# Cross-attention: k projected two heads ahead, its squares summed as two rounded parts

### What does this kernel compute?

```python
def rmsnorm(x, g, eps=EPS):
    var = jnp.mean(jnp.square(x), axis=-1, keepdims=True)
    return x * jax.lax.rsqrt(var + eps) * g
...
q = (hidden_states @ Wq).reshape(B, Sq, H, D)
k = (encoder_hidden_states @ Wk).reshape(B, Skv, H, D)
v = (encoder_hidden_states @ Wv).reshape(B, Skv, H, D)
q = rmsnorm(q, gq)
k = rmsnorm(k, gk)
scores = jnp.einsum('bqhd,bkhd->bhqk', q, k) * scale
attn = jax.nn.softmax(scores, axis=-1)
out = jnp.einsum('bhqk,bkhd->bqhd', attn, v)
return out.reshape(B, Sq, H * D) @ Wo
```

### What was edited?

k of a head is projected two heads ahead, in b = 3. The order of pieces is now 4, 5 in b = 0; 2, 3 in b = 1; 6, 7 in b = 2; 0, 1 (of the head after the next) in b = 3. ScalarE writes the square twice, once in float32 and once rounded; GpSimd subtracts to get the remainder; TensorE sums both parts by two rounded passes for each half. kg has a second buffer. The start follows the same order, and GpSimd rounds the projection weights a head earlier.

```diff
-        kg = s.sb("kg", [P, N])
+        ksq2 = s.sb("ksq2", [P, 2, N], F32R)
+        ones_r = s.sb("ones_r", [P, P], F32R)
+        kg = s.sb("kg", [P, 2, N])
...
-        pieces = [(0, 1), (2, 3), (4, 5), (6, 7)]
+        order = (0, 1, 4, 5, 2, 3, 6, 7)
+        at = {piece: n for n, piece in enumerate(order)}
+        pieces = [(1, 4, 5), (1, 2, 3), (1, 6, 7), (2, 0, 1)]
+
+        def pieces_of(h, b, last):
+            ahead, *pair = pieces[b]
+            return [(h + ahead, ahead, piece) for piece in pair if last is None or h + ahead <= last]
...
                 elif piece < 4:
-                    pe.wait_ge(read_v, 5 * g + piece - 1)
-                    ins = MM(bank, c.ones[:, :], ksq[:, half(h)], start=True, stop=True)
+                    pe.wait_ge(read_v, 5 * g + nth[4 + h])
+                    pe.wait_ge(ksq_ready, 2 * g + h + 1)
+                    for part in range(2):
+                        ins = MM(bank, ones_r[:, :], ksq2[:, part, half(h)], start=(part == 0), stop=(part == 1))
                 elif piece < 6:
-                    pe.wait_ge(read_a, 8 * g + piece - 1)
+                    pe.wait_ge(read_v, 5 * g + nth[h])
                     for kt in range(KD):
                         ins = three_passes(nc, bank, lambda i: wqk2[:, r, i, kt, :], lambda i: xt[:, i, kt, half(h)],
                                     first=(kt == 0), last=(kt == KD - 1))
                 elif piece == 6:
-                    pe.wait_ge(read_v, 5 * g + nth[4])
-                    pe.wait_ge(read_a, 8 * g + 6)
+                    pe.wait_ge(read_a, 8 * g + at[2] + 1)
                     for t in range(NT):
                         ins = MM(c.bank[:, P0, t:t + 1], qsq[:, t * P:(t + 1) * P], c.ones[:, 0:1], start=True, stop=True)
...
-                    if not last:
-                        for piece in pieces[b]:
-                            project(h + 1, 1 - r, next_trip, piece)
+                    for g, ahead, piece in pieces_of(h, b, last):
+                        project(g, (r + ahead) % 2, next_trip, piece)
...
+            ln.wait_parts(pe)
+            for piece in order[2:]:
                 project(0, 0, 0, piece)
-            ln.wait_parts(pe)
-            for piece in range(4, 8):
-                project(0, 0, 0, piece)
+            for piece in range(2):
+                project(1, 1, 0, piece)
             head(0, 0, 0, first=True)
...
                 if piece < 2:
-                    nc.scalar.activation(ksq[:, half(h)], bank, ACT.Square).then_inc(read_a, 1)
+                    nc.scalar.activation(ksq[:, half(h)], bank, ACT.Square)
+                    nc.scalar.activation(ksq2[:, 0, half(h)], bank, ACT.Square).then_inc(read_a, 1)
...
             for piece in range(2):
                 piece_work(0, 0, piece)
             ln.scalar_parts(nc, a, c, xt)
-            for piece in range(2, 4):
+            for piece in order[2:]:
                 piece_work(0, 0, piece)
-            for piece in range(4, 8):
-                piece_work(0, 0, piece)
+            for piece in range(2):
+                piece_work(1, 1, piece)
...
+            def split_squares(g):
+
+                for h in range(NH):
+                    pool.wait_ge(read_a, 8 * g + at[h] + 1)
+                    TT(ksq2[:, 1, half(h)], ksq[:, half(h)], ksq2[:, 0, half(h)].bitcast(F32), ALU.subtract).then_inc(ksq_ready, 1)
+
             split_qk(0, 0, 0)
             split_qk(1, 1, 0)
+            pool.wait_ge(ksq_rounded, 1)
+            split_squares(0)
             norm_k(0, 0)
+            split_squares(1)
             pool.wait_ge(rows_rounded, 1)
             TT(rows2[:, 1, :, :], ctx_rows[:, :, :], rows2[:, 0, :, :].bitcast(F32), ALU.subtract).then_inc(rows_split, 1)
+            split_qk(2, 0, 1)
             norm_k(1, 1)
-            with pool.Fori(1, HEADS // 2) as i:
-                for r in range(2):
-                    split_qk(2 * i + r, r, i)
-                    norm_k(2 * i + r, r)
+            with pool.Fori(1, HEADS // 2 - 1) as i:
+                split_squares(2 * i)
+                split_qk(2 * i + 1, 1, i)
+                norm_k(2 * i, 0)
+                split_squares(2 * i + 1)
+                split_qk(2 * i + 2, 0, i + 1)
+                norm_k(2 * i + 1, 1)
+            split_squares(HEADS - 2)
+            split_qk(HEADS - 1, 1, HEADS // 2 - 1)
+            norm_k(HEADS - 2, 0)
+            split_squares(HEADS - 1)
+            norm_k(HEADS - 1, 1)
...
                 if piece < 2:
-                    wait(ve, k_multiplied, 2 * g + h - 1)
-                    ins = nc.vector.tensor_scalar(kg[:, half(h)], bank, gg[:, 0:1], None, ALU.mult)
+                    wait(ve, k_multiplied, 2 * (g - 2) + h + 1)
+                    ins = nc.vector.tensor_scalar(kg[:, r, half(h)], bank, gg[:, 0:1], None, ALU.mult)
...
-            for piece in range(4):
+            for piece in range(2):
                 piece_work(0, 0, piece)
             ln.vector_parts(nc, ve, c, xt)
-            for piece in range(4, 8):
+            for piece in order[2:]:
                 piece_work(0, 0, piece)
+            for piece in range(2):
+                piece_work(1, 1, piece)
```

More of the change, by code:

```diff
@@ L1824, in attn1_stage @@
         turned_split, mixed_split, added = s.sem("turned_split"), s.sem("mixed_split"), s.sem("added")
+        ksq_rounded, ksq_ready = s.sem("ksq_rounded"), s.sem("ksq_ready")
         k_multiplied, k_rounded = s.sem("k_multiplied"), s.sem("k_rounded")
@@ L1879, in project @@
                 else:
-                    pe.wait_ge(read_v, 5 * g + nth[5])
+                    pe.wait_ge(read_a, 8 * g + at[3] + 1)
                     pe.wait_ge(wo_in[r], 16 * (trip + 1))
@@ L1921, in output, with head @@
                 ins.then_inc(out_in_psum, 1)
-            def head(h, r, next_trip, first=False, last=False):
+            def head(h, r, next_trip, first=False, last=None):
                 for b in range(B):
@@ L1955, in _ @@
                 head(2 * i + 1, 1, i + 1)
-            head(HEADS - 2, 0, HEADS // 2 - 1)
-            head(HEADS - 1, 1, None, last=True)
+            head(HEADS - 2, 0, HEADS // 2 - 1, last=HEADS - 1)
+            head(HEADS - 1, 1, None, last=HEADS - 1)
             n = 4 * HEADS
@@ L1972, in piece_work @@
             def piece_work(g, r, piece):
-                a.wait_ge(projected, 8 * g + piece + 1)
+                a.wait_ge(projected, 8 * g + at[piece] + 1)
                 h = piece % 2
@@ L2016, in round_mixed, with head @@
                 nc.scalar.copy(mixed[:, b % 2, 0, :], c.bank[:, M0, 0:L]).then_inc(mixed_rounded, 1)
-            def head(h, r, first=False, last=False):
+            def head(h, r, first=False, last=None):
                 for b in range(B):
@@ L2025, in head @@
                     exps(n, b, r)
-                    if not last:
-                        for piece in pieces[b]:
-                            piece_work(h + 1, 1 - r, piece)
+                    for g, ahead, piece in pieces_of(h, b, last):
+                        piece_work(g, (r + ahead) % 2, piece)
+            nc.scalar.copy(ones_r[:, :], c.ones[:, :]).then_inc(ksq_rounded, 1)
             for piece in range(2):
@@ L2043, in _ @@
                 head(2 * i + 1, 1)
-            head(HEADS - 2, 0)
-            head(HEADS - 1, 1, last=True)
+            head(HEADS - 2, 0, last=HEADS - 1)
+            head(HEADS - 1, 1, last=HEADS - 1)
             n = 4 * HEADS
@@ L2069, in norm_k @@
                 for h in range(NH):
-                    pool.wait_ge(read_a, 8 * g + 3 + h)
+                    pool.wait_ge(read_a, 8 * g + at[2 + h] + 1)
                     pool.wait_ge(read_v, 5 * g + 1 + h)
                     wait(pool, scored, 4 * (g - 1))
-                    TT(k[:, r, 0, half(h)], kg[:, half(h)], rk[:, half(h)], ALU.mult).then_inc(k_rounded, 1)
+                    TT(k[:, r, 0, half(h)], kg[:, r, half(h)], rk[:, half(h)], ALU.mult).then_inc(k_rounded, 1)
                     pool.wait_ge(k_rounded, 2 * g + h + 1)
-                    TT(rk[:, half(h)], kg[:, half(h)], rk[:, half(h)], ALU.mult).then_inc(k_multiplied, 1)
+                    TT(rk[:, half(h)], kg[:, r, half(h)], rk[:, half(h)], ALU.mult).then_inc(k_multiplied, 1)
                     pool.wait_ge(k_multiplied, 2 * g + h + 1)
                     TT(k[:, r, 1, half(h)], rk[:, half(h)], k[:, r, 0, half(h)].bitcast(F32), ALU.subtract).then_inc(k_ready, 1)
+            def split_squares(g):
+                for h in range(NH):
+                    pool.wait_ge(read_a, 8 * g + at[h] + 1)
+                    TT(ksq2[:, 1, half(h)], ksq[:, half(h)], ksq2[:, 0, half(h)].bitcast(F32), ALU.subtract).then_inc(ksq_ready, 1)
             split_qk(0, 0, 0)
             split_qk(1, 1, 0)
+            pool.wait_ge(ksq_rounded, 1)
+            split_squares(0)
             norm_k(0, 0)
+            split_squares(1)
             pool.wait_ge(rows_rounded, 1)
```

(9 more changed lines are left out.)

### Where does the old version spend its time?

One profiled execution on the slowest core, in us unless ns is written; L12 is line 12 of the kernel. 1 busy time (PEld: TensorE's weight loads), 2 busy tenths in 40 slices (PEclk: granted clock), 3 DMA queues, 4 the chain that ended last, 5 costly groups with the idle time before them and its releaser, 6 DMA issues. The chain is left out here.

```text
span 1164.1 us, 16461 instructions
## 1 busy us (share of the span) xinstructions
PE 892.9 (77%) x4956; PEld 649.2 (56%) x4956; DVE 875.1 (75%) x1510; ACT 610.6 (52%) x1219; POOL 517.8 (44%) x408
## 2 busy tenths in 40 slices
PE   6567757999996999999999975777777625784745
PEld 2122226887785888989889842444444413463523
DVE  6998986788866688887888878898788245466665
ACT  6545525322344687787777746445444222554445
POOL 0775732454443554645546212256666510553022
PEclk9678996999998899999999985799999856886857
DMA  4000016011101000000000030145555420000001
GB/s 108 1 1 0 1 31 225 28 45 36 36 18 46 28 15 28 24 17 27 14 27 14 2 122 1 34 97 115 110 123 122 98 54 1 1 1 6 0 1 37
DMA packets 39540, 49.24 MB, mean 42 GB/s; under 512 B 7665, under 2 KB 32129, under 8 KB 38753
## 3 DMA queue, kind: packets, MB, share of 16 engines
q1 hardware_dynamic: 33344, 39.71, 11.3%
q0 software_dynamic: 6144, 8.92, 4.7%
HBM read 40.87 MB, written 7.75 MB: 42 GB/s over the span
## 5 line engine op out<-in xcount | busy, mean ns | idle before, releaser
L590 POOL TENSOR_TENSOR ssm_dbu<-ssm_du,ssm_b_sb 128x1024 f32<-128x1024 f32 x31 | 74.1, 2390 | 56.2 <-DVE ssm_du L694 29.0
L2073 POOL TENSOR_TENSOR attn_k<-attn_kg,attn_rk 128x512 fp32r<-128x512 f32 x32 | 41.2, 1289 | 128.2 <-ACT attn_rk L1983 112.1
L1602 DVE TENSOR_TENSOR_SCAN mix_state<-bank,mix_dbu 128x1024 f32<-128x1024 f32 x32 | 73.2, 2287 | 20.5 <-POOL mix_dbu L1509 16.2
L280 PE MATMUL bank<-moe_xt,moe_w1s 128*128 128x512 f32 x288 | 76.0, 415 | 7.8 <-ACT moe_act L867 7.8
L1521 POOL DMA_INDIRECT sum_rows<-mix_y,mix_row x32 | 51.1, 1597 | 65.2 <-ACT mix_y L1430 51.0
L894 ACT CAST moe_hid<-moe_scaled 128x512 fp32r<-128x512 f32 x48 | 28.4, 619 | 97.8 <-DVE moe_scaled L1010 97.8
L655 DVE TENSOR_TENSOR_SCAN ssm_state<-bank,ssm_dbu 128x1024 f32<-128x1024 f32 x32 | 73.1, 2284 | 7.2 <-ACT bank L523 4.5
L2003 ACT ACTIVATE attn_probs<-bank,attn_shift,attn_rq 128x256 f32<-128x256 f32 x128 | 71.5, 566 | 4.9 <-DVE attn_shift L2122 4.6
L280 PEld LDWEIGHTS bank<-moe_w2s,moe_hid 128*128 128x128 f32 x576 | 72.2, 192 | 1.9
L280 PE MATMUL bank<-moe_w2s,moe_hid 128*128 128x256 f32 x576 | 72.8, 283 | 0.0
L423 PE MATMUL bank<-ssm_prod,ident 128*128 128x512 f32 x128 | 71.5, 689 | 0.0
(11 more groups left out here) (396 smaller groups left out, 2513.6 us busy)
## 6 DMA issues: line engine op xcount, KB each, us to landing
mix_gu<-in_gu SPq DMA_DIRECT2D x32, 256.0 KB, 3.4
moe_w<-in_w SPq DMA_DIRECT2D x24, 256.0 KB, 2.6
attn_wqkv<-in_wqkv SPq DMA_DIRECT2D x16, 256.0 KB, 2.7
mix_down<-in_down SPq DMA_DIRECT2D x32, 128.0 KB, 2.0
moe_wraw<-in_up SPq DMA_DIRECT2D x2, 1024.0 KB, 12.6
moe_wraw<-in_down SPq DMA_DIRECT2D x2, 1024.0 KB, 14.4
attn_wo<-in_wo SPq DMA_DIRECT2D x16, 128.0 KB, 2.5
X<-in_x SPq DMA_DIRECT2D x2, 512.0 KB, 5.4
```

Source lines behind the costliest of these rows:

```text
L280: ins = nc.tensor.matmul(out, x(i), y(j), start=not into and first and n == 0, stop=into or (last and n == len(terms) - 1), skip_group_che ...
L590: nc.gpsimd.tensor_tensor(dbu[:, r, :, :], du[:, :, columns(h)], b_sb[:, r, :].unsqueeze(1).to_broadcast([P, 2, HALF]), ALU.mult).then_inc ...
L1602: nc.vector.tensor_tensor_scan(flat(state[:, n % 2, :, :]), flat(c.bank[:, DECAY:DECAY + 2, :]), flat(dbu[:, n % 2, :, :]), 0.0, ALU.mult, ...
```

### How fast was the old version?

| what | value |
| --- | --- |
| time, median of 3 (lowest to highest) | 1167.84 us (1166.89 to 1168.08) |
| profiled execution: time, span | 1166.06 us, 1164.1 us |
| mean granted TensorE clock | 0.871 |
| busy in 480 to 516 us (36 us): PE, VectorE, ScalarE, GpSimd | 36.00, 29.24, 28.61, 19.34 us |
| granted clock in 480 to 516 us, in 372 to 390 us | 1.00, 0.81 |
| starts of scores, b = 0, 1, 2, 3 and the next head's b = 0 | 492.86, 496.83, 501.10, 506.44, 511.22 us |
| first scores of head 0, of head 15 | 383.38, 658.10 us |

### What did the forecast say?

TensorE set the pace before; after the change it would wait for k's chain through GpSimd. 1167.8 us plus 7 us for the heads and 5.5 us for the start gave 1180.3 us; forecast 1180 us, range 1171 to 1187.

### Did it help?

Change in run time: +1.5%.

The changed kernel takes 1183.03 us (median of 4 runs, 1181.55 to 1193.58); the kernel before took 1167.96 us. The ratio is 1.0148, 95% interval 1.0088 to 1.0208: slower by about 15 us, against a forecast of 1180 us (1171 to 1187).

What follows compares the result with a forecast made beforehand.

Steps and rivals of the forecast that it cites:

- the chain to k: Cross-attention heads: Ln, Exp and GpSimd stay about 13.45 us from b = 1 scores; TensorE's cover falls from 14.39 to 12.2 us.
- The saving on TensorE: Sums of k's squares: four float32 records hold TensorE about 1.7 us a head; the rounded form should take 0.86 us.
- The start: Cross-attention start: sums of squares follow q's projection and split, so GpSimd's first k multiply moves from 375.31 to near 381 us, about +5.5 us.
- The heads: Cross-attention heads: TensorE waits for k about 1.2 us each; period 18.8 us, +0.45 us, 15 times, about +7 us.
- The sum 5.34 + 13.45 us: Forecast head period: 5.34 us for b = 0 plus 13.45 us from b = 1 scores to k's end, 18.8 us.
- ScalarE gains about 1 us and GpSimd 2.6 us a head, both with room: Added work for the squares in each cross-attention head: both engines were said to have room for it.
- TensorE's own pace in b = 1: TensorE's step from b = 1 scores to b = 2 scores: 3.4 us, within 3.4 + 4.8 + 4.0 = 12.2 us.
- The way to the faster side: Chain from b = 1 scores to k under 12.2 us by earlier Ln; saves 0.85 us a head, about 1161 us; faster 0.09.

### Why was the prediction right, and where its reasons were short?

The kernel went from 1167.96 to 1183.03 us; 1180 us was forecast, with 1171 to 1187 as the range.

**Main cause: the chain to k has less TensorE work to hide behind.** TensorE goes through a head in four steps, b = 0 to 3, each from one batch's scores to the next's. The forecast said that after the scores of b = 1 the chain (Ln and Exp on ScalarE, then six GpSimd operations, 8.0 us) needs about 13.45 us, while the new order and the cheaper sums leave TensorE only 12.2 us of work up to the next head's first scores, where it had 14.39 us. This is what happened: TensorE waits for GpSimd's last operation up to 1.0 us a head, and the time from the b = 1 scores to the next head's is 13.4 to 13.8 us. Two runs show it. With the new order alone, plain float32 sums and none of the added work, the kernel took 1178.8 us against 1167.9, ratio 1.0091 (1.0060 to 1.0122), and in every one of heads 3 to 12 the scores start 0.13 us after GpSimd ends; the step of b = 3, which holds the wait, takes 4.28 us, where it takes 3.95 us with the chain shortened. And with the remainder of the squares left out, leaving two of the chain's six operations out as well took the kernel from 1181.6 to 1171.7 us and a middle head (the mean of heads 3 to 12 of 0 to 15) from 18.77 to 18.33 us: the wait for k was gone. The order makes about 11 us, where the whole change made 14 us on the same chip; in its profiled execution the start was 5.9 us longer than before and the 15 heads 6.6 us (18.75 against 18.31 us each).

**The saving on TensorE was real, and was swallowed.** The forecast had 0.86 us a head from rounded passes. With the passes alone in the old order (the squares' remainder left out) the kernel took 1162.8 us against 1167.9, ratio 0.9961, with a head 0.35 us shorter. In the new order the same passes gave nothing: with TensorE's sums cheap and no remainder on GpSimd, a head took 18.75 us, as with the float32 sums. The step of b = 1 fell from 4.28 to 3.49 us and the step of b = 3, which holds the wait for k, rose from 4.28 to 5.08 us.

**The start: right in kind, +5.5 us forecast, +5.3 us in one profiled execution and +7.4 us in the other.** The sums of k's squares now follow q's projection and splitting, so from the stage's first matmul to the first scores it takes 21.07 us and not 15.77 us. When the changed kernel was run again it took 23.14 us, with q's first projection at 4.40 us (granted clock 0.66) and not 3.01 us (1.00). That the first profile came within 0.2 us of the forecast is in part luck.

**The heads: the direction right, the size too small, +7 us forecast and +11.4 us measured.** A head was put at 18.8 us, 0.45 us more than before, fifteen times. Two things were larger.

Head 0 went from 17.7 to 20.5 us, +2.8 us, and took 20.5 us again when the kernel was run a second time. The forecast gave it the same 0.45 us as the others. With the order alone it took 19.05 us, so about half of its loss goes with the added work; the shift of b = 0 lasts 2.23 us there beside GpSimd's 128 x 1024 subtraction, and 0.16 us before. What each part of head 0's loss is due to was not isolated.

The middle heads went from 18.36 to 19.05 us, +0.69 us. The sum 5.34 + 13.45 us had the chain right, which mostly ends 13.4 to 13.5 us after the b = 1 scores, but b = 0 takes 5.41 us, and the 0.13 to 0.24 us from GpSimd's end to the scores had no term.

The step that failed is "ScalarE gains about 1 us and GpSimd 2.6 us a head, both with room", which put the added work at nothing. For ScalarE it held: with the second square kept and the remainder of the squares left out, a middle head took 18.77 us, as with neither. For GpSimd it did not: the remainder costs 0.28 us a middle head. Room in the busy time is not room on the path. The remainder takes GpSimd for 2.53 us at the beginning of b = 0 and pushes the rounding of the projection weights under the shift of b = 0; that shift (the scaled maximum that ScalarE's exponentials wait for), 128 x 2 elements and both inputs in SBUF, then lasts 0.98 us instead of 0.16 us and ends with GpSimd's instruction (506.63 and 506.61 us). The exponentials, the copies of q and the split of q are late, and ScalarE reaches the Ln of the chain later: GpSimd mostly began k 5.4 to 5.6 us after the b = 1 scores, and 5.24 us when the remainder was left out and the shift lasted 0.16 us. That took a head from 19.07 to 18.75 us. That this is near the 18.8 us forecast is a compensation: the chain then ends 13.22 us after the b = 1 scores, 0.23 us earlier than forecast, and the hand-over to TensorE and b = 0 take back 0.2 us. The Trainium skill, page "SBUF — State Buffer", section "Who interferes with whom", says that a VectorE instruction with two SBUF inputs contends with a GpSimd instruction that reads SBUF, and that the second to issue is blocked until the first ends; the trace agrees in both durations and ends. No run here took only the overlap away and kept the work, so the share of the overlap in these 0.3 us is read from the rows and not isolated.

**TensorE's own pace in b = 1 was put too low, and this was hidden.** The forecast had 3.4 us for that step. In the changed kernel it is mostly 3.9 to 4.1 us, as TensorE's output product waits for its input, mixed, from VectorE, and it costs nothing there, since it only shortens the wait for k that follows. It does show where the chain is not the limit: with the passes alone in the old order b = 1 took 3.95 us, and more than half of the 0.86 us was lost. It is also why the wait for k was 0.7 to 1.0 us and not the 1.2 us forecast.

**The chain was not the only limit.** The forecast treated the wait for k as the whole loss in the heads. With the chain 2.7 us shorter and all else as changed, the kernel took 1182.3 us, no better than 1181.8 us on the same chip: the wait for k went and TensorE waited as long for VectorE and ScalarE in b = 0 and b = 1. With the remainder of the squares left out as well it took 1171.7 us and a head 18.32 us. What is left over the 17.96 us of the old order with cheap passes is in b = 1. It goes with kg (k times its gains), which waits for ScalarE's second square (11.0 us in 420 to 640 us). That square was not taken away by itself, nor was q's work moved back, so this last share stays open.

**The way to the faster side did not come.** It asked for a chain under 12.2 us, by an earlier Ln; the chain took 13.4 to 13.5 us from the b = 1 scores to the end of GpSimd's last operation, about as long as before (13.45 to 13.57 us). Without the remainder of the squares GpSimd did begin k earlier, but by 0.2 to 0.3 us only (5.24 us after the scores, against 5.47 to 5.57).

### What carries over to other kernels?

When pieces of a software pipeline are reordered, measure for each long chain the distance from where it starts to where its result is needed, in work of the pacing engine: here the change took 2.2 us out of that distance (0.8 us by cheaper passes, the rest by the order) while the chain had 0.9 us of room, and a real saving on the pacing engine turned into a wait. Before work is put on an engine "with room", look at what else runs at that moment, here the small shift of VectorE, with both inputs in SBUF, beside GpSimd. Count the first round of a loop apart from the others: here head 0 alone lost 2.8 us. And when shortening the limiting chain gains nothing, take the second wait from the trace and remove both before the theory is dropped.

### What did the runs show that was not expected?

- A shift of 128 x 2 elements lasts 0.16 us by itself and up to 2.2 us beside GpSimd in the changed kernel. Of its 64 shifts 39 last over 0.25 us, and each of these ends within 0.03 us of a GpSimd instruction's end; in 400 to 650 us such shifts kept VectorE busy for 31.8 us, against 23.5 us before and 15.2 us with the remainder left out.
- Two limits stood within 0.02 us of each other in the middle heads (19.05 us as changed, 19.07 us with the chain shortened), so that removing the first alone showed as no gain at all.
- The start of the stage varies with the granted clock: q's first projection took 3.01 us at 1.00, and 4.40 us in a second execution of the same kernel that had 0.66 there; the starts were 21.07 and 23.14 us. A single profile of the start should not be taken for its mean.
